# Rows loaded ahead of the last weight pieces, v's product ahead of the turn of x, and an addition moved to GpSimd

## The edit

There are three edits. At the start of the experts' stage the gates' weights of chunk 0 are loaded as soon as the first 16 weight pieces are stored, then the rows of chunks 0 and 1, and only then does the queue wait for all 24 pieces and load `wo` of chunk 0. In attention one the v product comes ahead of the turn of x on TensorE, and the copies of both likewise on ScalarE. In attention two the addition of x and the summed expert output moves from VectorE to GpSimd for tiles 8 to 63.

```diff
 # attention0, scalar and tensor engines alike: the block of quad_at(s, 1, PREP)
-    xt: wait xn_ready, transpose x into ta        (PE)   / copy ta to xt        (ACT)
     ct: wait c_in, transpose ctx into tb          (PE)   / copy tb to ct        (ACT)
     v:  wait ct_ready, product with w4[:, 2, :]   (PE)   / copy tb to vq        (ACT)
+    xt: wait xn_ready, transpose x into ta        (PE)   / copy ta to xt        (ACT)
     k:  wait v_ready, product with w4[:, 1, :]    (PE)   / copy tb to kt        (ACT)
...
+    made.gates_stored = [(w_stored[k], len(range(k, 2 * E, WR)) * 16) for k in range(WR)]
...
 # attention1, gpsimd
         for s in range(FIRST, LAST):
+            n = s + ST
+            if has(n) and n >= HEAD:
+                g, j = divmod(n, QUAD)
+                pool.wait_ge(ysum_ready, n + 1 - HEAD)
+                pool.wait_ge(x_in[g % XR], (g // XR + 1) * 16)
+                if n == HEAD:
+                    pool.wait_ge(x2_ready, HEAD)
+                x = xq[:, g % XR, j, :]
+                nc.gpsimd.tensor_tensor(x, x, yq[g % YR][:, j, 0, :], ALU.add).then_inc(x2_ready, 1)
             n = s + YS
...
 # attention1, vector
-                else:
-                    dve.wait_ge(ysum_ready, n + 1 - HEAD)
-                    nc.vector.tensor_tensor(x, x, yq[g % YR][:, j, 0, :], ALU.add).then_inc(x2_ready, 1)
...
 # experts0, sync
-        for sem, value in before.w_stored:
+        for sem, value in before.gates_stored:
             sp.wait_ge(sem, value)
         sp.wait_ge(*before.table_ready)
-        load_weights(0)
+        expert0 = load_gates(0)
         starts = [sp.value_load(c.table[0:1, 0, n:n + 1], min_val=0, max_val=E * REGION) for n in range(3)]
         sp.wait_ge(*before.filled)
         for sem, value in before.scattered:
             sp.wait_ge(sem, value)
         load_chunk(0, starts[0])
         load_chunk(1, starts[1])
+        for sem, value in before.w_stored:
+            sp.wait_ge(sem, value)
+        load_weights(0, expert0)
         load_weights(1)
```

More of the change, by code:

```diff
@@ L700, in _ @@
                 nc.scalar.activation(pr[n % 2][:, :, :], pr[n % 2][:, :, :], ACT.Exp).then_inc(exp_done, 1)
[L701 to L705, removed]
             g = quad_at(s, 0, PREP)
@@ L716, in _ @@
                 nc.scalar.copy(vq[g % 2][:, :, :], tb[:, :].rearrange("p (t d) -> p t d", d=D)).then_inc(v_ready, 1)
+            g = quad_at(s, 1, PREP)
+            if g is not None:
+                act.wait_ge(xt_done, g + 1)
+                at_least(act, q_done, g)
+                nc.scalar.copy(xt[:, :], ta[:, :]).then_inc(xt_ready, 1)
             g = quad_at(s, 2, PREP)
@@ L811, in _ @@
                     ins_.then_inc(pt_done, 1)
[L813 to L819, removed]
             g = quad_at(s, 0, PREP)
@@ L833, in _ @@
                 ins_.then_inc(v_done, 1)
+            g = quad_at(s, 1, PREP)
+            if g is not None:
+                pe.wait_ge(xn_ready, (g + 1) * QUAD)
+                at_least(pe, qt_ready, g)
+                for t in range(QUAD):
+                    ins_ = nc.tensor.transpose(ta[:, t * P:(t + 1) * P], xn[g % 2][:, t, :], c.ident[:, :])
+                ins_.then_inc(xt_done, 1)
             g = quad_at(s, 2, PREP)
@@ L1117, in _ @@
                 g, j = divmod(n, QUAD)
-                dve.wait_ge(x_in[g % XR], (g // XR + 1) * 16)
                 x = xq[:, g % XR, j, :]
                 if n < HEAD:
+                    dve.wait_ge(x_in[g % XR], (g // XR + 1) * 16)
                     dve.wait_ge(y_in[g % YR], (g // YR + 1) * 16)
@@ L1583, in load_chunk, with load_gates @@
             sp.dma_start(xe[n % R][:, :, :], xe_d[bass.ds(start, CHUNK), :].rearrange("(p s) w -> p s w", s=S)).then_inc(xe_in[n % R], 16)
-        def load_weights(n):
+        def load_gates(n):
             e = sp.value_load(c.table[0:1, 1, n:n + 1], min_val=0, max_val=E - 1)
@@ L1589, in load_weights @@
                          w_d[bass.ds(e, 1), :, 0:4 * FF].rearrange("e p f -> p (e f)")).then_inc(wg_in[n % WR], 16)
+            return e
+        def load_weights(n, e=None):
+            if e is None:
+                e = load_gates(n)
             at_least(sp, yt_done, n - WR + 1)
```

## The program it belongs to

```python
x = x + xattn0(layernorm(x), ctx)      # 16 heads of 8, projections Wq, Wk, Wv, Wo
x = x + ffn0(layernorm(x))             # 8 experts, top 2, silu(gate) * pre, capacity limit
x = x + xattn1(layernorm(x), ctx)      # 16 heads, no projections
x = ffn1(x)                            # layernorm, 8 experts, top 1, gelu, residual
```

## Where the time went without the edit

| | |
|---|---|
| median of 3 runs | 1200.67 us (1198.65 to 1202.43) |
| the profiled execution: time, span | 1202.4 us, 1200.7 us |
| busy share of the span | PE 84%, DVE 69%, ACT 67%, POOL 58% |
| mean of one GpSimd addition of two 128x128 tiles (L1109), attention two | 458 ns |

### One profiled run, no edit

The page is one execution under the profiler, slowest core; times in us unless marked ns, Lnnn a source line. Parts: engine busy times, 40 slices in busy tenths (PEclk is TensorE's granted clock), DMA queues, the critical chain, the costliest instruction groups (busy, mean ns, idle before and its releaser), DMA issues. The chain is left out here.

```text
span 1200.7 us, 30031 instructions
## 1 busy us (share of the span) xinstructions
PE 1003.9 (84%) x9738; PEld 696.9 (58%) x9738; DVE 832.1 (69%) x2418; ACT 807.0 (67%) x1547; POOL 690.9 (58%) x1016
## 2 busy tenths in 40 slices
PE   5998888999984399999999999925998898994465
PEld 3565555556653278888888887713555555552244
DVE  5678888888886166665566666646999999984701
ACT  4897888889863166666666666615899888984032
POOL 5115555656577256666676666648577666433463
PEclk9999999999995599999999999966999999996579
DMA  5354645544339866666776666353355565423320
GB/s 148 96 169 135 195 129 175 167 125 129 103 113 357 294 204 217 231 207 210 222 226 223 228 207 210 100 147 92 104 148 135 132 151 130 103 62 122 99 80 27
DMA packets 157785, 190.69 MB, mean 159 GB/s; under 512 B 17137, under 2 KB 124308, under 8 KB 152640
## 3 DMA queue, kind: packets, MB, share of 16 engines
q1 hardware_dynamic: 146112, 168.57, 47.1%
q0 software_dynamic: 10624, 20.15, 5.2%
q10 hardware_dynamic: 896, 0.08, 0.1%
HBM read 122.32 MB, written 55.66 MB: 148 GB/s over the span
## 5 line engine op out<-in xcount | busy, mean ns | idle before, releaser
L1626 POOL DMA_INDIRECT y<-ex_ys,ex_xe x156 | 153.5, 984 | 118.5 <-ACT ex_ys L1662 80.6
L1711 DVE TENSOR_TENSOR ex_h<-ex_up,ex_sg 128x512 f32<-128x512 f32 x156 | 104.1, 687 | 140.8 <-ACT ex_sg L1679 140.6
L459 POOL DMA_INDIRECT xe<-at_rows,at_dest x128 | 126.1, 985 | 57.3 <-issue 55.6
L1679 ACT ACTIVATE ex_sg<-ex_gp 128x512 f32<-128x512 f32 x156 | 93.9, 602 | 74.6 <-PE ex_up L1946 74.5
L1651 ACT CAST ex_hh<-ex_h 128x512 fp32r<-128x512 f32 x156 | 95.6, 619 | 52.6 <-DVE ex_h L1711 52.6
L1637 POOL TENSOR_TENSOR ex_hl<-ex_h,ex_hh 128x512 fp32r<-128x512 f32 x78 | 99.9, 1316 | 28.3 <-ACT ex_hh L1651 27.2
L1269 PE MATMUL at_sc<-held_km,at_qt 64*64 64x512 f32 x512 | 92.1, 627 | 20.5 <-DVE at_pr L1137 19.2
L700 ACT ACTIVATE at_pr<-at_pr 128x1024 f32<-128x1024 f32 x64 | 68.5, 1070 | 47.6 <-DVE at_pr L598 47.4
L1279 PEld LDWEIGHTS at_pp<-held_ident,at_pr 128*128 128x128 f32 x512 | 55.5, 142 | 66.0 <-ACT at_pr L1208 66.0
L810 PEld LDWEIGHTS at_pp<-held_ident,at_pr 128*128 128x128 f32 x512 | 55.1, 141 | 61.0 <-ACT at_pr L700 46.0
L1208 ACT ACTIVATE at_pr<-at_pr 128x1024 f32<-128x1024 f32 x64 | 67.8, 1059 | 33.6 <-DVE at_pr L1137 33.6
(11 more groups left out here) (331 smaller groups left out, 2810.3 us busy)
## 6 DMA issues: line engine op xcount, KB each, us to landing
ex_wg<-w SPq DMA_DIRECT2D x39, 1024.0 KB, 5.6
ex_wo<-w SPq DMA_DIRECT2D x39, 512.0 KB, 3.7
w<-at_wout SPq DMA_DIRECT2D x24, 512.0 KB
ex_xe<-xe SPq DMA_DIRECT2D x39, 258.0 KB, 3.5
at_vd<-at_vq SPq DMA_DIRECT2D x64, 128.0 KB
at_vd<-in_ctx SPq DMA_DIRECT2D x32, 256.0 KB, 5.0
at_yq<-y SPq DMA_DIRECT2D x16, 512.0 KB, 5.6
rows<-at_rows SPq DMA_DIRECT2D x16, 512.0 KB, 3.0
```

The lines of the kernel that those rows point to most:

```text
L459: nc.gpsimd.indirect_dma_start(xe_d, bass.IndirectOffsetOnAxis(ap=dest[g % 2][:, k, j:j + 1].bitcast(U32), axis=0), rows[g % RR][:, j, k, ...
L1626: nc.gpsimd.indirect_dma_start(y_d, bass.IndirectOffsetOnAxis(ap=xe[n % R][:, j, D:].bitcast(U32), axis=0), ys[n % 2][:, j, :], None, boun ...
L1679: nc.scalar.activation(sg[f % 2][:, :], gp[f % 2][:, :], ACT.Silu).then_inc(silu_done, 1)
L1711: tt(h[n % 2][:, f, :], up[f % 2][:, :], sg[f % 2][:, :], ALU.mult).then_inc(h_done, 1)
```

## Forecast, written ahead of the run

It took TensorE's idle time before the experts, a wait for xn in attention one, and nearly full engines, VectorE most, in attention two as limits; -5, -6 and -7 us sum to -18 us, 1183 us, range 1172 to 1196.

## Timing with the edit

Faster: a run takes 0.76% less time than it did.

The changed kernel takes 1193.26 us (median of 6 runs, 1191.92 to 1195.03) beside 1201.7 us for the kernel before in the same comparison. The ratio is 0.9924, 95% interval 0.9908 to 0.994, or 9.1 us less (7.2 to 11.1). The forecast was 1183 us.

What follows compares the result with a forecast made beforehand.

Steps and rivals of the forecast that it cites:

- The addition: Attention two: 278 ns off VectorE in 56 of 64 tiles, GpSimd holding its extra 458 ns per tile; net -7 us.
- v's product: Attention one: four v products fill TensorE's 0.9 us wait per quad, some 14 us, perhaps half given back; -6 us.
- The loads: Start of experts' stage: rows issued near 398.6 instead of 404.51 if the last scatters have landed; -5 us.
- The strongest way to the other side: GpSimd's adds late for VectorE's statistics every step, 0.46 us in 56 tiles: +26 against -11 us, 1216 us; slower 0.05.

## Afterwards

### Why the prediction was right in direction and about twice too large

The kernel got 9.1 us faster (ratio 0.9924, 0.9908 to 0.994) where 18 were forecast. The main cause of the gain is the earlier load of the experts' first rows: with this part alone the kernel took 5.7 us less (3.6 to 7.7). The addition in attention two brought some 4 us net by the trace. The main cause of the shortfall is that v's product ahead of the turn of x gave 1.4 us where 6 were forecast, because ScalarE and not TensorE set the length of that step; the second cause is the addition, 4 us where 7 were forecast.

- The loads. The forecast said that the rows do not need the late weight pieces, would be issued 5.9 us sooner, and would bring 5 us. The size was right: with the loads' order changed alone the kernel took 1199.29 us beside 1204.69, ratio 0.9953. SyncE had waited 4.8 us for the last weight stores before it loaded rows that don't need them. The forecast's condition, that the last scatters had landed by then, did not hold: SyncE now waits for the last one (1.8 us in the changed kernel, 2.7 with this part alone), and the rows go out 6.5 us after the issue of the last store where 3.5 were forecast and 9.4 were measured before. After the issue of the last store the first product of the experts came 3.7 us sooner in the changed kernel's profile, and 3.8 us sooner by the means of two profiles with the old order of loads and four with the new.
- v's product, forecast 6 us: the failed step. It said that TensorE's wait of 0.9 us per quad (four tiles) for `xn`, the normalised x that ScalarE makes, and VectorE's wait in the same step for `db`, the tile in which TensorE hands over the attention output, would turn into time, half of it given back. The waits did disappear (6.3 us of VectorE's in seven quads became 0.2), but with v's move alone the kernel took 1203.1 us beside 1204.26, 1.4 us less (0.1 to 2.8), and a steady quad took 21.33 us where it had taken 21.34. From one exp to the next ScalarE had 5.81 us of work in that step and no idle time in either order, and TensorE and VectorE waited later instead, 7.0 us more for exp and 7.6 us more for `db` in another step. That ScalarE hid the gain is shown by taking its four copies of v out of both kernels: a quad then takes 20.87 us in the old order and 19.97 in the new, the full 0.90 us, and the stage is 6.6 us shorter in the new order.
- The addition, forecast 7 us net: the direction was right, the size was not. VectorE is the busiest engine before and after (for 128.4 of 133.6 us and 123.6 of 130.2), and a quad fell from 16.64 to 16.22 us, over the whole stage 4.7 us; at its start 0.8 us was lost where 2 to 3 were forecast, because VectorE waits there for GpSimd, up to 3.65 us once where it was 2.92. The term was mis-sized twice. First, 278 ns were taken as the price of an addition, but it takes 0.198 us from its start to the next one's, or 0.79 us per quad instead of 1.11. Second, about 0.35 us of an ordinary quad came back. Of that 0.17 us is a longer wait for TensorE's `db`, and 0.19 us is in VectorE's addition of attention output and x. That addition ran beside GpSimd's sum of the two expert outputs in both kernels; in a steady quad it started 0.28 us behind the sum and took 0.33 us before, and started 0.08 us behind it and took 0.53 us after.
- The strongest way to the other side, GpSimd's additions late for VectorE in every step, did not happen in the steady part: with x's addition left out on every engine a quad took 16.23 us, the same. At the start of the stage it did: there the first exp came 1.6 us sooner without it. Nor was ScalarE the next limit in attention two: without its copies of v a quad stayed at 16.23 us.

The parts measured or traced alone add to 11.0 us (5.7, 1.4 and 3.9), and the whole is 7.2 to 11.1; the experts' stage was 0.7 us longer in the changed kernel's profile. The addition was not run alone: taking the two measured parts from the whole leaves 2.0 us for it, and the trace 3.9, which the widths of the intervals allow. Why the wait for `db` grew by 0.17 us per quad was read from the trace and not tested.

### What to carry to other kernels

Before a wait is priced, look whether in the same step some other engine never idles from its first instruction of that step to its first of the next, as ScalarE did here for 5.81 us from exp to exp. If so, the wait is slack as long as that engine's work stays, and taking it out moves it elsewhere. Price an instruction on a full engine by the time from its start to the next one's start (0.198 us here), and not by its duration (0.278). Data that a wait guards for no reason is worth loading ahead of it, and the next landing in line sets what that is worth.

### What the runs showed of the hardware

VectorE's 128x128 addition of attention output and x took 0.29 us alone. Behind the start of a GpSimd addition of two 128x128 tiles it took the longer the closer it followed: 0.33 us at a distance of 0.28 us, 0.44 at 0.16, 0.53 at 0.08. Behind a GpSimd multiplication of one tile by a column it took 0.45 us at 0.06 and 0.29 or 0.30 at 0.2 and more. A few single cases, most with starts within 0.04 us of each other, do not follow this. I had taken work on GpSimd as free for VectorE as long as GpSimd has idle time.

VectorE's 128x128 addition of x and the expert output lasted 278 ns in the profile and stood 198 ns from the start of the next instruction.
